# A gated cross-attention block on one core: ctx, x, out and the feed-forward weights laid out on the host, and the first pair projected and scored in halves

## What was changed

The host hands x, out, ctx, Wo, W_fc, W_proj, b_fc, B_fc and B_proj over in the order in which the kernel's tiles hold them, ctx and the four weights with features on partitions. So ctx is loaded whole and GpSimd splits it (a copy and a subtraction for each pair; VectorE does it for the first pair); TensorE no longer turns ctx, the two LoRA factors or the two feed-forward weights, and the copies of turned tiles cover only x's half. The low part of the first feed-forward weight and the gated second one move from VectorE to GpSimd. For the first pair x is turned first; features 0 to 3 are projected and scored, then features 4 to 7; the second pair's x is turned between them, and batch 0's values are projected before slot 0.

```diff
+FIRST_JOBS = [("qk", 0), ("qk", 1), ("qk", 2), ("qk", 3)]
 LAST_JOBS = [("v", 0), ("v", 1)]
-FIRST_JOBS = [("v", 0), ("v", 1), ("qk", 0), ("qk", 1), ("qk", 2), ("qk", 3)]
...
-        C = sb("C", [P, 2, 2 * P])
+        CT = sb("CT", [P, BATCHES * P])
...
+        BfcT = sb("BfcT", [RANK, FF])
+        BprT = sb("BprT", [RANK, P])
...
+        FIRST_BANKS = (O0, O1, T0, T1, A2, A3, O0, O1)
+        FIRST_TURN, TURN_1, FIRST_V = A0, T1, (T0, O0)
         TURN_X = (O1, O1, O1, O0, O1, O0, O1, O0)
...
-            load_ctx(0, 0)
+            sp.dma_start(CT[:, 0:2 * P], ctx[:, 0:2 * P]).then_inc(ld_c0, 16)
             sp.dma_start(Wk_raw[:, 0:HALF], Wk[:, 0:HALF]).then_inc(ld_wk0, 16)
-            sp.dma_start(Wq_raw[:, HALF:], Wq[:, HALF:]).then_inc(ld_wq1, 16)
+            sp.dma_start(Wk_raw[:, HALF:], Wk[:, HALF:]).then_inc(ld_wk1, 16)
             sp.dma_start(maskb[:, 0:4 * P], maskb_v[:, 0:4 * P].to_broadcast([P, 4 * P]))\
...
+            sp.dma_start(CT[:, 2 * P:4 * P], ctx[:, 2 * P:4 * P]).then_inc(ld_c1, 16)
...
+            sp.dma_start(CT[:, 4 * P:], ctx[:, 4 * P:]).then_inc(ld_c2, 16)
+            sp.dma_start(Wo_sb[:, :, :], Wo.rearrange("p (q d) -> p q d", d=P)).then_inc(ld_wo, 16)
+            sp.dma_start(X[:, 6 * P:], x[:, 6 * P:]).then_inc(ld_x2, 16)
...
+                sp.dma_start(out[:, 4 * c * P:(4 * c + 4) * P], X[:, 4 * c * P:(4 * c + 4) * P])\
...
+            def ctx_split(i, c):
+                if c >= 2:
+
+                    pool.wait_ge(v_done, 4 * (2 * i + c - 1))
+                keys, of = (slice(None), c % 2, slice(2 * P, 4 * P)), bass.ds((4 * i + 2 * c) * P, 2 * P)
+                pool.tensor_copy(tT_hi[keys], CT[:, of]).then_inc(ctx_hi, 1)
+                pool.wait_ge(ctx_hi, 2 * i + c)
+                pool.sem_inc(pool_passed, 1)
+                pool.tensor_tensor(tT_lo[keys], CT[:, of], tT_hi[keys].bitcast(F32), ALU.subtract)\
+                    .then_inc(ctx_lo, 1)
...
                     pair_resid(i, c // 2 + 2)
+                    ctx_split(i, c // 2 + 2)
...
+            def weight_1_lo():
+                pool.wait_ge(w1_hi_ready, 1)
+                pool.tensor_tensor(W1_lo[:, :], Wt[:, 0, :], W1_hi[:, :].bitcast(F32), ALU.subtract)\
+                    .then_inc(w12_ready, 1)
+
+            def weight_2():
+                pool.wait_ge(wprep, 14)
+                pool.tensor_tensor(W2T[:, :, :].rearrange("p c d -> p (c d)"), Wt[:, 1, :],
+                                   gates[:, 1:2].to_broadcast([P, FF]), ALU.mult).then_inc(w12_ready, 1)
...
+            act.dma_start(X[:, 0:2 * P], x[:, 0:2 * P]).then_inc(ld_x0, 16)
...
-                act.activation(tT_hi[:, c % 2, :], bank[:, :], ACT.Copy).then_inc(thi_done, 1)
+                act.activation(tT_hi[:, c % 2, 0:2 * P], bank[:, 0:2 * P], ACT.Copy).then_inc(thi_done, 1)
...
             weights_hi(Wk_hi, Wk_raw, 0, ld_wk0).then_inc(w_hi, 1)
+            act.wait_ge(turn_done, 1)
+            act.activation(tT_hi[:, 0, 0:2 * P], FIRST_TURN[:, 0:2 * P], ACT.Copy).then_inc(thi_done, 1)
+            weights_hi(Wq_hi, Wq_raw, 0, ld_wq0, -SCALE).then_inc(w_hi, 1)
             weights_hi(Wk_hi, Wk_raw, 1, ld_wk1).then_inc(w_hi, 1)
-            act.wait_ge(turn_done, 1)
-            act.activation(tT_hi[:, 0, 0:2 * P], T1[:, 0:2 * P], ACT.Copy).then_inc(thi_done, 1)
...
+            turn_hi(0, 1, TURN_1)
+            exps(0, 0, 0)
...
-                dve.tensor_tensor(tT_lo[:, c % 2, :], bank[:, :], tT_hi[:, c % 2, :].bitcast(F32),
-                                  ALU.subtract).then_inc(tlo_done, 1)
+                dve.tensor_tensor(tT_lo[:, c % 2, 0:2 * P], bank[:, 0:2 * P],
+                                  tT_hi[:, c % 2, 0:2 * P].bitcast(F32), ALU.subtract)\
...
             pair_stats(0, 0)
+            dve.wait_ge(ld_c0, 16)
+            dve.tensor_copy(tT_hi[:, 0, 2 * P:], CT[:, 0:2 * P]).then_inc(c0_hi, 1)
             dve.wait_ge(c0_hi, 1)
-            dve.tensor_tensor(tT_lo[:, 0, 2 * P:], T0[:, 2 * P:], tT_hi[:, 0, 2 * P:].bitcast(F32),
+            dve.tensor_tensor(tT_lo[:, 0, 2 * P:], CT[:, 0:2 * P], tT_hi[:, 0, 2 * P:].bitcast(F32),
                               ALU.subtract).then_inc(c0_lo, 1)
             pair_norm(0, 0)
             wk_split()
             dve.wait_ge(thi_done, 1)
-            dve.tensor_tensor(tT_lo[:, 0, 0:2 * P], T1[:, 0:2 * P], tT_hi[:, 0, 0:2 * P].bitcast(F32),
-                              ALU.subtract).then_inc(tlo_done, 1)
+            dve.tensor_tensor(tT_lo[:, 0, 0:2 * P], FIRST_TURN[:, 0:2 * P],
+                              tT_hi[:, 0, 0:2 * P].bitcast(F32), ALU.subtract).then_inc(tlo_done, 1)
+            wq_split(0)
+            dve.wait_ge(ld_x1, 16)
+            pair_stats(0, 1)
+            wq_split(1)
+            first_qk_copy(1)
+            first_qk_copy(3)
+            pair_norm(0, 1)
             dve.wait_ge(consts_set, 3)
             dve.wait_ge(ld_mask0, 16)
             batch_bias(0, 0)
-            wq_split(0)
-            wq_split(1)
-            dve.wait_ge(ld_x1, 16)
-            pair_stats(0, 1)
-            first_qk_copy(1)
-            first_qk_copy(3)
+            mask_max(0, 0, 0)
             first_qk_copy(5)
             first_qk_copy(7)
 
@@ -614,11 +634,10 @@
                 dve.tensor_scalar(Wo_sb[:, :, :], Wo_sb[:, :, :], gates[:, 0:1], None, ALU.mult)\
...
-            def weight_1():
-                dve.wait_ge(w1_hi_ready, 1)
-                dve.tensor_tensor(W1_lo[:, :], O1[:, :], W1_hi[:, :].bitcast(F32), ALU.subtract)\
-                    .then_inc(w12_ready, 1)
-
-            def weight_2():
-                dve.wait_ge(wm_turned, 2)
-                dve.tensor_scalar(W2T[:, :, :], O1[:, :].rearrange("p (c d) -> p c d", d=P),
-                                  gates[:, 1:2], None, ALU.mult).then_inc(w12_ready, 1)
...
-                pe.wait_ge((ld_c0, ld_c1)[c % 2], 16 * (i + c // 2 + 1))
-                for n in range(4):
-                    m = pe.transpose(bank[:, n * P:n * P + P],
-                                     (xn, C)[n // 2][:, c % 2, n % 2 * P:n % 2 * P + P], ident[:, :])
+                for r in range(2):
+                    m = pe.transpose(bank[:, r * P:r * P + P], xn[:, c % 2, r * P:r * P + P], ident[:, :])
...
+                        pe.wait_ge(ctx_lo, 2 * i + pair)
...
             pe.wait_ge(ident_set, 2)
-            warm(4)
-            pe.wait_ge(ld_c0, 16)
-            first_turn(C, T0, 2 * P).then_inc(c0_turned, 1)
-            warm(3)
+            warm(12)
+            pe.wait_ge(ln_done, 1)
+            first_turn(FIRST_TURN)
             pe.wait_ge(c0_lo, 1)
             pe.wait_ge(w_hi, 1)
             for j in range(4):
                 first_project(Wk_hi, Wk_lo, j, 2 * P, range(2))
-            pe.wait_ge(ln_done, 1)
-            first_turn(xn, T1, 0).then_inc(turn_done, 1)
             pe.wait_ge(wk_lo0, 1)
             for j in range(4):
                 first_project(Wk_hi, Wk_lo, j, 2 * P, range(2, 3))
+            pe.wait_ge(tlo_done, 1)
+            pe.wait_ge(wq_lo, 1)
+            for j in range(4):
+                first_project(Wq_hi, Wq_lo, j, 0).then_inc(qk_done, 1)
             pe.wait_ge(wk_lo1, 1)
             for j in range(4, FEATS):
                 if j == 6:
-                    pe.wait_ge(tlo_done, 1)
+                    pe.wait_ge(qk_out, 2)
+                if j == 7:
+                    pe.wait_ge(qk0_dve, 1)
                 first_project(Wk_hi, Wk_lo, j, 2 * P)
-            for j in range(FEATS):
-                if j % 4 == 0:
-                    pe.wait_ge(wq_lo, j // 4 + 1)
+            pe.wait_ge(qk_out, 4)
+            pe.wait_ge(qk0_dve, 2)
+            scores(0, 0, range(4))
+            pe.wait_ge(wq_lo, 2)
+            for j in range(4, FEATS):
                 first_project(Wq_hi, Wq_lo, j, 0).then_inc(qk_done, 1)
+            turn(0, 1, TURN_1)
+            pe.wait_ge(qk_out, FEATS)
+            pe.wait_ge(qk0_dve, 4)
+            scores(0, 0, range(4, FEATS))
+            for n in range(2):
+                pe.wait_ge(wv_lo, n + 1)
+                project_v(0, 0, n, FIRST_V[n])
...
+            def lora_ba(n):
                 pe.wait_ge(ld_lora, 80)
                 if n == 0:
+                    m = pe.matmul(O1[:, :], Afc[:, :], BfcT[:, :], start=True, stop=True)
+                else:
                     for c in range(CHUNKS):
-                        t = pe.transpose(O1[0:RANK, c * P:c * P + P], Bfc[:, c, :], ident[:, :])
-                else:
-                    t = pe.transpose(O1[0:RANK, 0:P], Bpr[:, :], ident[:, :])
-                t.then_inc(bT_turned, 1)
-
-            def lora_ba(n):
-                pe.wait_ge(bT_ready, n + 1)
-                if n == 0:
-                    for c in range(CHUNKS):
-                        m = pe.matmul(O1[:, c * P:c * P + P], BT[:, c * P:c * P + P], Afc[:, :],
+                        m = pe.matmul(O1[:, c * P:c * P + P], Apr[:, c * P:c * P + P], BprT[:, :],
```

(198 more changed lines are left out.)

32 lines of the change are left out of this document (6 added, 26 removed).

## What the kernel has to compute

```
def attn(q, k, v, Wq, Wk, Wv, Wo, bo):        # 16 heads of 64, INNER = 1024
    qh, kh, vh = split_heads(q @ Wq), split_heads(k @ Wk), split_heads(v @ Wv)
    dots = einsum('bhid,bhjd->bhij', qh, kh) * 64 ** -0.5
    dots = where(mask or j > i, -max, dots)
    return merge_heads(einsum('bhij,bhjd->bhid', softmax(dots), vh)) @ Wo + bo
def lin(x, W, b, A, B):                       # W fake-quantised to 8 bits, LoRA of rank 16
    return x @ fake_quant(W).T + b + 2 * (x @ A.T) @ B.T
def ffn(h): return lin(gelu(lin(h, W_fc, b_fc, A_fc, B_fc)), W_proj, b_proj, A_proj, B_proj)  # 128 -> 512 -> 128
x = x + tanh(g_xattn) * attn(layernorm(x), ctx, ctx, Wq, Wk, Wv, Wo, bo)
x = x + tanh(g_ffn) * ffn(layernorm(x))
```

## The kernel as it stood

| | before |
|---|---|
| time, median of 3 runs | 460.31 us (459.64 to 460.33) |
| the profiled execution's own time | 460.25 us |
| its span in the trace | 458.4 us |
| TensorE (PE) busy | 449.3 us, 98% |
| VectorE (DVE) busy | 348.9 us, 76% |
| ScalarE (ACT) busy | 334.9 us, 73% |
| GpSimd (POOL) busy | 179.0 us, 39% |
| chain that ended last | PE 92%, DVE 4%, issue 1%, POOL 1%, DMA 1% |
| ctx loads, each 128 KB | 2.1 us from issue to landing |
| last stores, two of 128 KB | 1.8 us from issue to landing |

### One profiled run, no edit

The page is one execution under the profiler, slowest core; times in us unless marked ns, Lnnn a source line. Parts: engine busy times, 40 slices in busy tenths (PEclk is TensorE's granted clock), DMA queues, the critical chain, the costliest instruction groups (busy, mean ns, idle before and its releaser), DMA issues.

```text
span 458.4 us, 13773 instructions
## 1 busy us (share of the span) xinstructions
PE 449.3 (98%) x4519; PEld 415.3 (91%) x4519; DVE 348.9 (76%) x1684; ACT 334.9 (73%) x1279; POOL 179.0 (39%) x189
## 2 busy tenths in 40 slices
PE   8889999999999999999999999999999999999997
PEld 7779999999999999999989999889999998899897
DVE  4878878787877878787888898878879879735541
ACT  3798777777777777777778887677777778645532
POOL 2464434344443344343434333344345445423420
DMA  7910000000000000000000000000000000001012
GB/s 223 277 27 13 2 14 2 11 0 11 0 11 0 11 0 11 0 11 0 12 2 13 2 9 6 1 14 1 2 1 2 2 1 3 1 1 46 27 44 69
DMA packets 14988, 10.21 MB, mean 22 GB/s; under 512 B 2177, under 2 KB 13073, under 8 KB 14945
## 3 DMA queue, kind: packets, MB, share of 16 engines
q1 hardware_dynamic: 13712, 8.48, 6.5%
q10 hardware_dynamic: 1232, 1.18, 0.8%
HBM read 7.56 MB, written 2.10 MB: 21 GB/s over the span
## 4 chain that ended last, share of the span: by engine, by line
PE 92%; DVE 4%; issue 1%; POOL 1%; DMA 1%; ACT 0%; SPq 0%; DVEq 0%; POOLq 0%
PE A L837 13%; PE T L849 13%; PE O L879 12%; PE O L867 12%; PE A L770 10%; PE A L772 10%; PE A L771 10%; PE T L1044 6%; PE A L779 1%; DVE v L472 1%; DVE prob L495 1%; PE A L935 1%; DMA prob<-in_L_xattn_Wk 1%; POOL prob L253 1%; PE O L1013 1%
## 5 line engine op out<-in xcount | busy, mean ns | idle before, releaser
L253 POOL TENSOR_TENSOR prob<-prob,invsum 128x512 f32<-128x512 f32 x128 | 133.4, 1046 | 222.3 <-DVE invsum L503 222.3
L347 ACT ACTIVATE prob<-prob,rowmin 128x128 f32<-128x128 f32 x512 | 198.0, 393 | 1.3 <-DVE rowmin L495 1.3
L495 DVE CUSTOM_DVE_ANT_0 prob<-A,bias 128x128 f32<-128x128 f32 x512 | 112.9, 286 | 15.3 <-PE A L837 14.4
L347 ACT ACTIVATION_READ_ACCUMULATOR prob<-prob,rowmin 128x1 f32 x512 | 98.8, 193 | 0.0
L356 ACT ACTIVATE probT<-T 128x512 f32<-128x512 f32 x64 | 37.7, 589 | 78.8 <-PE T L849 78.7
L849 PE MATMUL T<-ident,prob 128*128 128x128 f32 x512 | 68.9, 277 | 1.1 <-POOL prob L253 1.0
L837 PE MATMUL A<-qk 64*128 64x128 f32 x1024 | 65.8, 278 | 1.8 <-DVE v L472 1.1
L341 ACT ACTIVATE qk<-A 128x512 f32<-128x512 f32 x120 | 65.0, 587 | 2.6 <-PE A L772 1.9
L837 PEld LDWEIGHTS A<-qk 64*128 64x128 f32 x1024 | 59.8, 188 | 7.3 <-issue 6.3
L867 PEld LDWEIGHTS O<-probT,v 128*64 128x64 f32 x1024 | 55.2, 137 | 9.5 <-issue 8.9
L472 DVE COPY v<-A 128x512 f32<-128x512 f32 x64 | 43.8, 686 | 26.3 <-PE A L772 25.5
(11 more groups left out here) (159 smaller groups left out, 741.0 us busy)
## 6 DMA issues: line engine op xcount, KB each, us to landing
C<-in_ctx SPq DMA_DIRECT2D x16, 128.0 KB, 2.1
out<-X SPq DMA_DIRECT2D x7, 256.0 KB, 2.3
Wo_sb<-in_L_xattn_Wo SPq DMA_DIRECT2D x1, 512.0 KB, 7.8
maskb<-in_mask_BxS_bf SPq DMA_DIRECT2D x1, 448.0 KB, 13.0
prob<-in_L_xattn_Wk SPq DMA_DIRECT2D x1, 256.0 KB, 4.0
prob<-in_L_xattn_Wk ACTq DMA_DIRECT2D x1, 256.0 KB, 4.1
prob<-in_L_xattn_Wq SPq DMA_DIRECT2D x1, 256.0 KB, 5.5
prob<-in_L_xattn_Wq ACTq DMA_DIRECT2D x1, 256.0 KB, 6.8
```

What stands on the lines that cost most here:

```text
L253: pool.tensor_tensor(pr, pr, invsum[:, c % 2, 4 * g:4 * g + 4].unsqueeze(2) .to_broadcast([P, 4, P]), ALU.mult).then_inc(prob_done, 1)
L347: e = act.activation(prob[:, c % 2, h, :], prob[:, c % 2, h, :], ACT.Exp, bias=rowmin[:, c % 2, h:h + 1], scale=-1.0, accum_out=rowsum[:, ...
L495: m = dve.tensor_tensor_reduce(prob[:, c % 2, h, :], A[g][:, n * P:n * P + P], bias[:, c % 2, :], 1.0, FMAX, ALU.add, ALU.min, rowmin[:, c ...
```

## On the chip

Faster: a run takes 1.4% less time than it did.

| | before | after |
|---|---|---|
| time, median of 4 runs each, taken side by side | 460.32 us | 454.06 us (453.7 to 454.34) |
| ratio, with its 95% interval | | 0.9864 (0.9847 to 0.9881) |
| span in the trace | 458.4 us | 451.9 us |
| PE / DVE / ACT / POOL busy, us | 449.3 / 348.9 / 334.9 / 179.0 | 443.2 / 344.1 / 329.6 / 197.7 |
| DMA packets | 14988 | 4636 |

What follows compares the result with a forecast made beforehand. The prediction took TensorE to bound the kernel. Savings of 4.2 (ctx transposes) + 1.6 (other transposes) + 1.0 (opening) + 0.2 (last store) = 7.0 us gave 453.3 us, range 451.4 to 455.6.

Steps and rivals of the forecast that it cites:

- The bound: From 33 to 240 us TensorE, busy 206.62 of 207.00 us, bounds; a removed matmul comes off the time, no new bound elsewhere.
- The ctx transposes: Two ctx transposes per pair leave TensorE; fifteen later pairs make 3.5 to 4.6 us, say 4.2 us.
- the upper price: Two ctx transposes of a pair hold TensorE for 0.31 us, from 32.75 to 33.06, with the change of operands.
- The 13 other transposes: Eight transposes of feed-forward weights and five of LoRA factors, at 0.12 to 0.15 us each, make 1.6 us.
- The opening: Scoring half of batch 0 early closes most of TensorE's 0.65 and 1.00 us waits; normalising x first costs; net 1.0 us.
- The last store: At the end of the kernel, the last store in longer runs gives perhaps 0.2 us.
- The way to the other side: GpSimd's added copy and subtraction delay its fourth multiplication; TensorE waits 0.6 us per odd slot: 9 us more, 462.3 us, unlikely.

## Afterwards

### Why the forecast of 453.3 us held, and which of its terms did not

The main cause. TensorE is busy in 207.00 of 207.00 us of the slots, and the change takes 43 transposes of 128x128 from it there: two of ctx in each of 15 pairs, and 13 of feed-forward weights and LoRA factors. With the same number put back, and all else left as changed, the span rose from 451.9 to 456.7 us: 4.8 of the 6.5 us. The median rose by 4.4 us (454.06 to 458.45), and by 4.8 us if each is taken as a ratio to the kernel before that was timed beside it (0.9864 and 0.9969). Sixteen slots then took 191.20 us, as before the change, against 189.31 us without them.

- The bound. The step said that a matmul taken out of a slot comes off the time, while VectorE and ScalarE are no new bound. It was right: the sixteen slots had the same 191.20 us with the long copies of before and with the short ones.
- The ctx transposes, forecast at 4.2 us (0.23 to 0.31 us a pair, 15 pairs). Measured: 0.22 to 0.24 us a pair, 3.2 us for the 14 pairs that are turned behind the start of slot 1's scores. The mis-sized step is the upper price: it took the distance from the first ctx transpose to the attention behind it, 0.31 us, and in this is a change of operands that the turn of x pays all the same. The stage from the turn's start to the attention shrank from 0.58 to 0.36 us, and these 0.22 us are the price. What the pair turned in slot 0 gained is not separated from the rest of the opening.
- The 13 other transposes, forecast at 1.6 us. Put back they cost 1.36 us. In the same slots another 0.4 us went that the forecast did not name: a wait of 0.38 us before the scores of slot 19, for VectorE's copy of the values, is gone. It stayed gone with all transposes put back (slot 18 took 12.60 us before the change, and 12.14 us so), so it is not TensorE's removed work that took it away. In slot 18 VectorE now does one of two weight reductions and no longer copies a LoRA factor; that this is the reason is read from the trace and was not tried alone.
- The opening, forecast at 1.0 us net: waits of 0.65 and 1.00 us closed by scoring in halves, less a few tenths for normalising x first. The amount is near (1.41 us at slot 1's scores), but the step is wrong. Other waits took the place of the closed one: TensorE stood still for 3.81 us before slot 1's scores, and stands still for 3.87 us now. The 0.65 us before the second pair's queries is gone, but 0.66 us has come in the middle of batch 0's scores; 0.99 us for GpSimd stands where 1.00 us stood. What shrank is TensorE's busy time, 19.45 to 17.98 us, and in it the distance of the first projections, 0.21 us before and 0.12 us after. The price of normalising first was 0.54 us (the first projection at 6.58 instead of 6.04 us). The old order with six instead of three idle products, and so without the stand of 0.72 us before its first projection, had slot 1's scores 1.18 us earlier; the other 0.23 us are not separated between the transposes of slot 0 and the new order. The halves by themselves are worth about 0.2 us, an estimate from traces, and the time without them was 0.9873 of before against 0.9864, inside the intervals.
- The last store, forecast at 0.2 us in longer runs. From VectorE's last addition to the end it is 2.63 us before (455.77 to 458.4) and 2.59 us after (449.31 to 451.9): 0.04 us less. Packets fell from 14988 to 4636, but not the time behind the last result.
- The way to the other side: GpSimd's new split of ctx holds back its fourth multiplication of an odd slot, for 9 us on top. It did not happen. The room was even larger than the forecast said: the 1.77 us that it took for this room stand before a multiplication of an even slot. Before the fourth one, behind the turn at 223.73 us, GpSimd was idle for 3.98 us before the change, and after it, behind the split, still 2.52 us:

```profile
222.08 0.40 POOL L247 CAST tT_hi<-CT 128x256 fp32r x1
222.67 0.73 POOL L250 TENSOR_TENSOR tT_lo<-CT,tT_hi 128x256 fp32r<-128x256 f32 x1 [0.19 <-POOL tT_hi L247]
225.91 1.04 POOL L239 TENSOR_TENSOR prob<-prob,invsum 128x512 f32<-128x512 f32 x1 [2.52 <-DVE invsum L520]
```

The sum by these readings: 3.2 + 1.36 + 0.4 + 1.41 + 0.04 = 6.4 us, of 6.5 us in the spans. The total of the forecast, 7.0 us, is closer than its terms deserve: the transposes and the store were put too high, the opening too low and for a wrong reason, and the wait in slot 18 was not in it. That these partly cancel is luck.

The Trainium skill, "TensorE: Matmul & The Clock Gate", Part 4 on the transpose, gives about 275 ns for one 128x128 transpose in bf16 in a kernel's context. The durations in this trace, in float32, agree (272 ns), but two of them cost 0.22 us when put back, so the duration is not the price.

What stays open is how often each opening gets the quick pace. Each kernel has one trace, the two with seven idle products differ, and the timed gain of six idle products in the old order (0.9989, up to 1.0) is smaller than its traced 1.2 us. So the share of the pace in the opening is shown in traces and not in the timed runs; the cost of the transposes is shown in both.

### What to carry to other kernels

Where one engine is busy without a gap for hundreds of microseconds, price what you take from it by how much the stage shrinks, from the start of the work in front to the start of the work behind, in the same stage with and without it; a neighbour's change of operands stays. Then put the work back in idle form, to see that the gain is that and not what came with it. An opening of some microseconds should be read from several traces: here the arrival of one load and the pace of TensorE each moved it by more than scoring in halves did.

### What the runs showed of the hardware

- TensorE's pace at the start has two levels that the granted clock does not show. The 128x256 products started 0.21 us apart or 0.12 us apart, nearly a factor of two, which reads as the levels of 1.2 and 2.4 GHz, while the granted clock reads 1.00 in both. In the kernel before, TensorE had stood still for 0.72 us before the slow ones; with six idle products it had not, and the third distance was quick.
- That level was not the same from one execution to the next, in two kernels that are alike up to there: seven idle products and 1.25 us of standing still were followed by 0.12 us once, and 1.27 us of standing still by 0.21 us the other time. The Trainium skill, "TensorE: Matmul & The Clock Gate", Part 1, says of the number of slow matmuls at the start that it is run-variable; these two runs agree.
- The same load (256 KB of x, fourth in its queue) let VectorE start at 8.95, 9.17, 9.25, 9.60 and 10.46 us in five kernels with the same loads, up to 1.5 us apart.
- GpSimd's copy and subtraction of 128x256 took 0.40 and 0.73 us.
